# Layer 1's query rows normalised in the feed-forward stage, its queries made of split half-precision parts

### Which function is being tuned?

```python
x = x + jnp.tanh(g_xattn[0]) * _L0_xattn_ref(_layernorm(x), ctx, ctx, mask_1x1xSxS2, ...)
x = x + jnp.tanh(g_ffn[0]) * _L0_ffn_ref(_layernorm(x), k0, k1, k2, s0, s1, s2)   # 256 -> 1024 -> 1024 -> 256
x = x + jnp.tanh(g_xattn[1]) * _L1_xattn_ref(_layernorm(x), ctx, ctx, mask_BxSxS2, Wq, Wk, Wv, Wo, bo)
x = x + jnp.tanh(g_ffn[1]) * _L1_ffn_ref(_layernorm(x), Wr, W1, W2)               # 8 experts
# in _L1_xattn_ref: Q = einsum('btd,ed->bte', query, Wq); softmax(Q K / 4 under the mask) V, 16 heads
```

### What does the change do?

Layer 1's queries get a class of their own, NormedQueries. The feed-forward stage measures each finished group y on VectorE in the step after next (between hidden tiles 2 and 6), takes the root on ScalarE, normalises y in place and GpSimd stores it so; x_and_bias stays as it was. The query stage loads these rows, turns them, splits them into high and low half-precision parts, and makes three half-precision products with the split weights in place of one full-precision product. In each of its steps the turn of group p comes before the products of group p-1, not behind them. The weights Wq of layer 1 are split in the setup. The wait for the end of the feed-forward stage, and VectorE's memsets behind it, move from before the queries into attention step 1.

```diff
@@ setup
-            "wq": [sb(f"wq{n}", [P, KC, D], F32) for n in range(2)],
+            "wq": [sb("wq0", [P, KC, D], F32), [sb(f"wq1_{part}", [P, KC, D], F16) for part in ("high", "low")]],
-            act.wait_ge(raw_loaded, 64)
+            act.wait_ge(raw_loaded, 80)
@@ queries of layer 1
+class NormedQueries:
+    def sync(self, sp, s):
+        if s < NG:
+            if s > 1:
+                sp.wait_ge(self.turned, KC * (s - 1))
+            sp.wait_ge(self.ffn.stored[s % 2], 16 * (s // 2 + 1))
+            sp.dma_start(self.xg[s % 2][:, :, :], self.x_rows[s]).then_inc(self.x_loaded[s % 2], 16)
...
+    def vector(self, dve, s):
+        p, q = s - 1, s - 2
+        if 0 <= p < NG:
+            for c in range(KC):
+                dve.wait_ge(self.xt_high_ready, KC * p + c + 1)
+                dve.tensor_tensor(self.xt_low[p % 2][:, c, :], self.turn_bank[p % 2][c][:, 0:GT],
+                                  self.xt_high[p % 2][:, c, :], ALU.subtract).then_inc(self.xt_ready, 1)
+        if 0 <= q < NG:
...
+                dve.scalar_tensor_tensor(out=self.low[q % 2][:, c, :], in0=self.q_bank(q, c)[:, 0:GT], scalar=1 / W_SCALE,
...
+    def tensor(self, pe, s):
+        p, q = s - 1, s - 2
+        if 0 <= p < NG:
+            pe.wait_ge(self.x_loaded[p % 2], 16 * (p // 2 + 1))
...
+                    last = pe.transpose(self.turn_bank[p % 2][c][:, b * S:(b + 1) * S],
+                                        self.xg[p % 2][:, b, c * P:(c + 1) * P], self.m["ident"][0:S, 0:S])
+                last.then_inc(self.turned, 1)
+        if 0 <= q < NG:
+            if q == 0:
+
+                pe.wait_ge(self.ffn.y_ready, G * NG)
+            pe.wait_ge(self.xt_ready, KC * (q + 1))
+            high, low = self.m["wq"][1]
+            for j in range(KC):
+
+                wait(pe, self.low_ready, KC * q + j - 2)
+                for c in range(KC):
+                    for n, (w, part) in enumerate(((high, self.xt_high), (high, self.xt_low), (low, self.xt_high))):
+                        last = pe.matmul(self.q_bank(q, j)[:, 0:GT], w[:, c, j * P:(j + 1) * P], part[q % 2][:, c, :],
+                                         start=c == 0 and n == 0, stop=c == KC - 1 and n == 2)
+                last.then_inc(self.q_ready, 1)
@@ attention: sync
+        def leave_ffn():
+            sp.wait_ge(ffn.y_ready, G * NG)
+            for n in range(2):
+                sp.wait_ge(ffn.stored[n], 16 * NG // 2)
+                sp.wait_ge(ffn.based_stored[n], 16 * NG // 2)
+            sp.dma_start(wr[:, :, :], router.rearrange("(c p) e -> p c e", p=P)).then_inc(wr_loaded, 16)
...
+            if layer and s.value == 1:
+                leave_ffn()
@@ attention: vector (prepare holds the waits for the stores and the memsets that stood at the start)
+            if layer and s.value == 1:
+                prepare()
...
-        run_quads(3, B + LAG, dve, ORDER[done:], queries.vector, body, low_beside)
+        run_quads(3, B + LAG, dve, ORDER[done + 1:] if layer else ORDER, queries.vector, body, low_beside)
@@ feed-forward: gpsimd
-                pool.dma_start(take(out_rows, p.value), y[p.slot][:, :, :]).then_inc(stored[p.slot], 16)
                 pool.wait_ge(y_based_ready, G * (p.value + 1))
                 pool.dma_start(take(based_rows, p.value), xg[p.slot][:, :, :]).then_inc(based_stored[p.slot], 16)
-
-        for s in range(NG + 1):
+            t = s.back(2)
+            if t.exists(NG):
+                pool.wait_ge(y_normed, t.value + 1)
+                pool.dma_start(take(out_rows, t.value), y[t.slot][:, :, :]).then_inc(stored[t.slot], 16)
+
+        for s in range(NG + 2):
@@ feed-forward: vector
+        def measure_y(t):
+            for b in range(G):
+                dve.wait_ge(y_ready, G * t.value + b + 1)
+                last = dve.bn_stats(y_stats[:, b, :], y[t.slot][:, b, :])
+            last.then_inc(y_measured, 1)
...
+        def scale_y(t):
+            dve.wait_ge(y_dev_ready, t.value + 1)
+            dve.reciprocal(y_scale[:, :], y_dev[:, :]).then_inc(y_scaled, 1)
...
+        def norm_y(t, half):
...
+            for b in range(2 * half, 2 * half + 2):
+                last = dve.tensor_scalar(y[t.slot][:, b, :], y[t.slot][:, b, :], y_mean_var[:, b, 0:1],
+                                         y_scale[:, b:b + 1], ALU.subtract, ALU.mult)
...
+                if t.exists(NG):
+                    if z == 2:
+                        measure_y(t)
+                    if z == 4:
+                        scale_y(t)
+                    if z in (5, 6):
+                        norm_y(t, z - 5)
...
+        last = Step((NG - 1) // 2, (NG - 1) % 2)
+        after.queries.vector(dve, 1)
+        measure_y(last)
+        after.queries.vector(dve, 2)
+        scale_y(last)
+        norm_y(last, 0)
+        norm_y(last, 1)
@@ feed-forward: scalar
+        def root_y(t):
+            act.wait_ge(y_measured, 2 * t.value + 2)
+            act.activation(y_dev[:, :], y_mean_var[:, :, 1], ACT.Sqrt, bias=m["eps"][0:S, :]).then_inc(y_dev_ready, 1)
...
+                if t.exists(NG) and z == 3:
+                    root_y(t)
```

More of the change, by code:

```diff
@@ L46 @@
 LARGEST = 3.0e38
-FFN_SIZE, EARLY_SIZE, SPARE_SIZE = 91520, 55552, 16384
+FFN_SIZE, EARLY_SIZE, SPARE_SIZE = 91712, 47488, 16384
 CTX_SIZE = 24448
@@ L228, in sem @@
             return sems.new(name)
-        raw = {(w, n): ctx.enter_context(nc.sbuf_tensor(f"raw_w{w}{n}", [P, KC, D], F32)) for w in "kv" for n in range(2)}
+        raw = {(w, n): ctx.enter_context(nc.sbuf_tensor(f"raw_w{w}{n}", [P, KC, D], F32)) for w, n in (("k", 0), ("k", 1), ("v", 0), ("v", 1), ("q", 1))}
         k_in = [ctx.enter_context(nc.sbuf_tensor(f"k{n}_in", [P, *shape], U8))
@@ L260, in _ @@
                 for n, name in enumerate((f"L0_xattn_w_{w}", f"L1_xattn_W{w}")):
-                    dst = raw[w, n] if w in "kv" else m["w" + w][n]
-                    sp.dma_start(dst[:, :, :], chunked(a[name])).then_inc(raw_loaded if w in "kv" else weights_loaded, 16)
+                    dst = raw[w, n] if (w, n) in raw else m["w" + w][n]
+                    sp.dma_start(dst[:, :, :], chunked(a[name])).then_inc(raw_loaded if (w, n) in raw else weights_loaded, 16)
             for n, b in enumerate((a["L0_xattn_b_o"], a["L1_xattn_bo"])):
@@ L266, in _ @@
             sp.wait_ge(cleared, 1)
-            sp.wait_ge(weights_loaded, 96)
+            sp.wait_ge(weights_loaded, 80)
         @block.gpsimd
@@ L317, in _ @@
             dve.tensor_scalar(w[2][:, :, :], k_in[2][:, :, :], 2.0, -1.0, ALU.mult, ALU.add)
-            dve.wait_ge(weights_loaded, 96)
+            dve.wait_ge(weights_loaded, 80)
             for n in range(2):
@@ L343, with __init__ @@
 class Queries:
-    def __init__(self, m, layer, x_in, mask, q_split, sb, sem, ffn):
-        self.m, self.layer, self.mask, self.ffn = m, layer, mask, ffn
+    def __init__(self, m, x_in, mask, q_split, sb, sem):
+        self.m, self.mask = m, mask
         self.xg = [sb(f"xg{n}", [S, G, D], F32) for n in range(2)]
-        if not layer:
-            self.mask_in, self.mask_f = sb("mask_in", [S, S2], I32), sb("mask_f", [S, S2], F32)
-            self.seen = sb("seen", [S, 2], F32)
+        self.mask_in, self.mask_f = sb("mask_in", [S, S2], I32), sb("mask_f", [S, S2], F32)
+        self.seen = sb("seen", [S, 2], F32)
         self.stats, self.mean_var = sb("stats_q", [S, G, 6], F32), sb("mean_var_q", [S, G, 2], F32)
@@ L381, in sync @@
                 sp.wait_ge(self.xn_ready, s - 1)
-            if self.layer:
-                sp.wait_ge(self.ffn.stored[s % 2], 16 * (s // 2 + 1))
             sp.dma_start(self.xg[s % 2][:, :, :], self.x_rows[s]).then_inc(self.x_loaded[s % 2], 16)
@@ L415, in vector @@
             dve.wait_ge(self.scaled, 2 * p + 1)
-            seen_all = of_group(self.m["seen"], p) if self.layer else self.seen[:, 0:1].to_broadcast([S, G])
+            seen_all = self.seen[:, 0:1].to_broadcast([S, G])
             dve.tensor_tensor(self.scale[:, :], self.scale[:, :], seen_all, ALU.mult).then_inc(self.scaled, 1)
@@ L440, in vector @@
             last.then_inc(self.var_ready, 1)
-        if s == 0 and not self.layer:
+        if s == 0:
             self.keep_mask(dve)
@@ L473, in tensor @@
             pe.wait_ge(self.xt_ready, KC * (q + 1))
-            if not self.layer and q == 1:
+            if q == 1:
                 pe.wait_ge(self.kept, 1)
-            if self.layer and q == 0:
-                pe.wait_ge(self.ffn.y_ready, G * NG)
             for j in range(KC):
@@ L482, in tensor @@
                 for c in range(KC):
-                    last = pe.matmul(self.q_bank(q, j)[:, 0:GT], self.m["wq"][self.layer][:, c, j * P:(j + 1) * P],
+                    last = pe.matmul(self.q_bank(q, j)[:, 0:GT], self.m["wq"][0][:, c, j * P:(j + 1) * P],
                                      self.xt[q % 2][:, c, :], start=c == 0, stop=c == KC - 1)
@@ L487, in tensor @@
             pe.wait_ge(self.xn_ready, p + 1)
```

(138 more changed lines are left out.)

### What did one profiled run look like?

The page is one execution under the profiler, slowest core; times in us unless marked ns, Lnnn a source line. Parts: engine busy times, 40 slices in busy tenths (PEclk is TensorE's granted clock), DMA queues, the critical chain, the costliest instruction groups (busy, mean ns, idle before and its releaser), DMA issues.

```text
span 1643.8 us, 40785 instructions
## 1 busy us (share of the span) xinstructions
PE 1475.2 (90%) x15371; PEld 1073.2 (65%) x15371; DVE 1068.0 (65%) x3571; ACT 817.9 (50%) x1907; POOL 904.2 (55%) x976
## 2 busy tenths in 40 slices
PE   0889999999998598999996879999999999659994
PEld 0457777777776265666664457777777777547773
DVE  5777777777775344555555767777777777436661
ACT  3456666666665222222222456766667666524441
POOL 0077777777776111211111267778888888743441
PEclk9999999999999699999998999999999999879997
DMA  5764445444440252222324855555666664144430
GB/s 152 193 143 103 107 102 107 103 103 103 104 87 19 58 160 79 76 75 75 84 89 121 205 105 111 118 114 112 113 128 117 117 109 95 45 152 153 145 101 8
DMA packets 215627, 176.39 MB, mean 107 GB/s; under 512 B 70154, under 2 KB 207823, under 8 KB 215432
## 3 DMA queue, kind: packets, MB, share of 16 engines
q1 hardware_dynamic: 208776, 160.35, 42.5%
q0 software_dynamic: 6656, 13.45, 2.8%
HBM read 95.86 MB, written 44.82 MB: 86 GB/s over the span
## 4 chain that ended last, share of the span: by engine, by line
PE 54%; DMA 5%; POOL 2%; DVE 2%; issue 1%; ACT 1%; SPq 1%; POOLq 0%; DVEq 0%; ACTq 0%
PE bank L1753 14%; PE bank L1941 5%; PE bank L1927 5%; PE bank L1002 4%; PE bank L1032 4%; PE bank L938 4%; PE bank L959 4%; PE bank L1050 3%; PE bank L1764 3%; DMA q_stack_a<-max_t_a 3%; PE bank L1028 1%; PE bank L1081 1%; DMA x_and_bias<-xg_f 1%; PE bank L1058 1%; PE bank L483 1%
## 5 line engine op out<-in xcount | busy, mean ns | idle before, releaser
L1186 ACT ACTIVATE probs_a<-bank 125x448 f32<-125x448 f32 x768 | 384.6, 540 | 19.0 <-PE bank L1032 9.7
L810 POOL TENSOR_TENSOR probs_a<-probs_a,mask_keep 125x448 int32<-125x448 int32 x256 | 285.1, 1136 | 92.8 <-ACT probs_a L1186 92.6
L1367 DVE CUSTOM_DVE_ANT_0 masked_scores_a<-bank,mask_add_a 112x375 bf16<-112x375 f32 x512 | 262.7, 547 | 111.7 <-PE bank L1002 111.5
L810 POOL TENSOR_TENSOR probs_a<-probs_a,keep_a 125x448 int32<-125x448 int32 x256 | 286.0, 1135 | 69.2 <-ACT probs_a L1186 67.3
L1367 DVE CUSTOM_DVE_ANT_0 masked_scores_a<-bank,mask_add 112x375 bf16<-112x375 f32 x512 | 260.8, 550 | 70.3 <-PE bank L1002 66.7
L1002 PE MATMUL bank<-k_stack_a,q_stack_a 96*128 96x375 f16 x1024 | 291.8, 325 | 5.8 <-DVE row_max_a L1367 4.6
L1032 PE MATMUL bank<-q_stack_a,k_stack_a 97*128 97x224 f16 x1536 | 253.3, 260 | 8.8 <-DMA q_stack_a<-max_t_a 7.8
L875 POOL TENSOR_TENSOR ctx_low_a<-ctx_in_a,ctx_high_a 128x375 f16<-128x375 f32 x128 | 113.1, 904 | 162.1 <-ACT ctx_high_a L1164 162.0
L1032 PEld LDWEIGHTS bank<-q_stack_a,k_stack_a 97*128 97x128 f16 x1536 | 146.7, 98 | 69.2 <-DMA q_stack_a<-max_t_a 9.3
L1753 PE MATMUL bank<-h0h_f,ffn_w 128*128 128x448 f16 x512 | 181.6, 355 | 0.0
L1753 PE MATMUL bank<-h0l_f,ffn_w 128*128 128x448 f16 x512 | 181.4, 354 | 0.0
(11 more groups left out here) (213 smaller groups left out, 3198.2 us busy)
## 6 DMA issues: line engine op xcount, KB each, us to landing
k_stack_a<-k_high_a SPq DMA_DIRECT2D x256, 96.0 KB, 3.9
ctx_in_a<-in_ctx_dram SPq DMA_DIRECT2D x64, 375.0 KB, 3.6
w_in_e<-in_L_ffn_W_dram SPq DMA_DIRECT2D x14, 1024.0 KB, 8.5
k_stack_a<-k_low_a SPq DMA_DIRECT2D x128, 96.0 KB, 4.0
q_stack_a<-q_split SPq DMA_DIRECT2D x128, 84.0 KB, 3.5
q_split<-high_a SPq DMA_DIRECT2D x32, 224.0 KB, 3.7
mask_in_f<-in_mask_BxSxS_if_dram SPq DMA_DIRECT2D x8, 656.2 KB, 6.3
mask_keep<-keep_f SPq DMA_DIRECT2D x8, 656.2 KB
```

What stands on the lines that cost most here:

```text
L810: pool.tensor_tensor(bits, bits, cols, ALU.mult).then_inc(masked, 1)
L1186: act.activation(probs[:, i, :], score_bank[i % 3][0:CK, 0:GT], ACT.Exp, scale=DK ** -0.5).then_inc(exped, 1)
L1367: dve.tensor_tensor_reduce(masked_scores[:, use_of[x.value, h] % 3, :], bank_of(x, h)[0:S, 0:S2], mask_add[x.four][:, 0:S2], 1.0, -LARGEST ...
```

### How fast was the old version?

| what | value |
|---|---|
| median of three runs | 1645.32 us (1645.32 to 1648.41) |
| the profiled execution's own time | 1645.61 us |
| its span | 1643.8 us |
| PE, PEld, DVE, ACT, POOL busy | 1475.2, 1073.2, 1068.0, 817.9, 904.2 us |
| 840 to 850 us: PE, DVE, ACT busy, DMA share | 10.00, 6.47, 4.49 us, 0.63 |
| 880 to 890 us: the same | 1.43, 4.45, 1.05 us, 0.49 |
| 900 to 910 us: the same | 6.76, 6.06, 3.93 us, 0.99 |
| 940 to 960 us: the same | 12.37, 12.23, 7.30 us, 0.74 |

### What did the forecast say?

It took TensorE to bound layer 0's feed-forward stage and a chain without such a bound to set the handover. 13.5 - 10 + 1 gave +4.5 us, so 1650 us, range 1636 to 1661 us.

### What happened to the run time?

Run time stayed within half a per cent, down by 0.28%.

The changed kernel took 1642.93 us (median of 9 runs, 1640.41 to 1647.38) where the kernel before took 1648.34 beside it (9 runs): ratio 0.9972, 95% interval 0.9959 to 0.9985. It is faster, by some three to five microseconds. The page of the profiled execution, first part: busy time, share of the span, instructions.

A forecast was written before the change was run, and what follows sets the result against it.

The forecast's parts named there:

- extra waits in the feed-forward stage: Layer 0's feed-forward stage: normalising groups there leaves TensorE waiting some 1.9 us a step, in seven steps, +13.5 us.
- a shorter handover: From the last feed-forward row to the last query product, a 59 us chain: the gain was put at 10 us.
- a longer setup: Setup: the extra weight split costs about 1 us.
- ScalarE's root: Feed-forward stage: the root waits for the statistics, stands before the next activation and adds to the same wait; no separate size.
- shorter products: Handover: a group's 3.02 us of full-precision products becomes twelve at 0.19 us, 2.3 us.
- less VectorE work: Handover: VectorE's share of a group falls from about 5 us to about 2.5.
- the last group's later store: End of the feed-forward stage: stored some 8 us behind the last row; the attention's memories wait for it.

### Why was the prediction wrong?

It forecast 1650 us from 1645, slower; the kernel is 0.16 to 0.28% faster. The kinds of cost were named rightly: extra waits in the feed-forward stage, a shorter handover, a longer setup. Their sizes were off, and the sign with them. (Seven times 1.9 us is 13.3, not 13.5; the 10 us of the handover and the 1 us of the setup were put down without a sum.) In the table the measured values are means of two traces of either kernel (for the kernel before, its own and one with its early tiles 192 bytes higher, whose ratio was 1.0005).

| term of the sum | predicted | measured |
|---|---|---|
| feed-forward stage | +13.5 us | +6.0 us (842.6 to 848.5) |
| handover | -10 us | -6.5 us (75.4 to 68.9) |
| setup | +1 us | +1.6 us (34.7 to 36.3) |
| attention of layer 1 and the rest | 0 | about -3 us, open |

- **The step that failed is the cost of the feed-forward stage, seven steps with 1.9 us of waiting each.** In each step VectorE got 3.6 us more to do between the first-layer tiles, and TensorE waits for what VectorE doesn't make up. Six of the steps cost 1.48 us: VectorE made up 0.9 us where the sum left 0.4, and its lead covered 1.2 us where the sum had 1.3. The first of the seven was taken for one like the others, and it isn't. It waits for a load that waits for the store of x_and_bias (the copy of y with layer 1's bias), and that store runs beside a 3.6 MB transfer that clears the experts' rows. The change no longer issues the store of y ahead of x_and_bias, which took 8.85 us in place of 10.93; TensorE waited 2.6 us in place of 6.0, its granted clock behind that wait was 0.86 in place of 0.72, and the step became 2.8 us shorter (47.40 to 44.58 us). The prediction read one steady step and multiplied it; the first one had another bound. Six times 1.48 less 2.8 is 6.1 us. That it is the order of the two stores is read from the traces (10.14 to 10.93 us in three kernels with y first, 8.85 to 9.04 in five without); no run changed the order alone.
- **That the wait comes from VectorE's work between the first-layer tiles was right.** With the normalisation moved to the second layer's tiles alone, where VectorE has gaps, the six steps take 38.71 us again, 8.9 us less together. The kernel takes 1634.6 us, 8 to 10 us less than the change (ratio 0.9923 where the change has 0.9972 and 0.9984). That ScalarE's root adds to the wait shows too: in each step VectorE stands idle for 0.29 us, for the ScalarE tile behind the root.
- **The handover was judged too well, and for a part of the wrong reasons.** The prediction credited shorter products and less VectorE work, and charged the last group's later store, which holds the attention's memories. With full-precision products alone put back the kernel took 1643.5 us (0.9992 against 0.9984), so the split is worth a microsecond or so, and the intervals don't tell it from nothing. What the prediction did not count is that the loads of the groups 2 to 4, and the work on them, no longer stand behind the wait for the stage's last stores. Group 2's load starts 2.0 us after the last feed-forward row; before the change it was 7.6 us, and with the waits put back into the changed kernel 12.5 us. With them put back the handover takes 76.5 us, no less than before, and the kernel 1650.2 us (1.0027), 7 us more than the change at 0.9984. With the waits alone moved in the kernel before, the handover is 73.0 us in one trace, so the 68.9 us need the rest of the change as well. Which part of the rest does it (less VectorE work, turns ahead of products, the split), no run tells apart.
- **The attention behind the handover was taken as fixed.** In the first pair of traces it was 4.9 us shorter. Two executions of the same instructions differ by 3.4 us there (465.4 and 462.0), so a part is chance; three of the five traces of kernels in the changed order show 460.5 us, so a part may be due to the change. No run settles it.

The errors of the two large terms, 7.5 us too much in the feed-forward stage and 3.5 us too much gain in the handover, cancel in part. The four measured terms sum to -2 us where the runs show -3 to -5, so single traces don't place the last few microseconds.

The main cause of the measured outcome: the waits for the end of the feed-forward stage, moved from before the queries into attention step 1. With them alone in the kernel before, the time falls to 0.9970 (0.9954 to 0.9986) of it; without them alone, the changed kernel is slower than before (1.0027). So without the moved waits the rest of the change costs 0.27%, or 4 us; with them it brings nothing that the intervals show (0.9972 and 0.9984 against 0.9970). What it takes above all is the normalisation between the first-layer tiles of the feed-forward stage, 8.9 us in six steps.

### What carries over to other kernels?

Where a stage hands over to the next, look first at which waits stand ahead of work that doesn't need them: moving waits behind independent work was worth as much here as the whole change that held it. Work put into a stage that another engine bounds is free only in the stretches where its own engine has gaps; look for the tile, not the stage average (VectorE was busy for 22.0 of the 40 us from 640 to 680 us before the change, and had no gap between the first-layer tiles; with the same work moved to the second layer's tiles the kernel took 1634.6 us). And check the first and second step of a pipelined stage by themselves before multiplying a steady step: they can have another bound.

### What did the runs show of the hardware?

A transfer's time depends on what else is under way. The row-maximum transfer moves 1.8 KB and took 5.26 to 7.69 us at the end of the handover in these traces, behind query and key transfers, and 3.88 to 5.72 us where the chain of the kernels before and after shows it later in the attention. In the first pair of traces it was issued 1.5 us earlier after the change, took 1.5 us longer and landed at the same time. The store of x_and_bias (4 x 112 x 256 numbers of 4 bytes, 459 KB) took 3.65 to 3.73 us where it was issued ahead of a second store, 5.05 to 5.19 us behind one, and 8.85 or 10.93 us beside the 3.6 MB transfer. The Trainium skill (DMA: Bandwidth & Descriptors, Anatomy of one DMA — SWDGE (gpsimd) path) fits 2.0 us and the bytes at 436 GB/s; an estimate by that page is 3.1 us for this store, and the shortest in any of the traces is 3.63 us.

TensorE's granted clock in the handover was 1.00 from 880 to 890 us, 0.66 from 900 to 910 and again 0.66 from 940 to 960, with TensorE idle between transfers (it waited 5.06 us for the row maxima before 953.28). These are means over its two levels, 1.2 and 2.4 GHz (0.5 and 1.0); the same twelve products took 3.97 us while it was down and 2.27 us at the full clock.

VectorE's consecutive instructions overlap a little: an h0l_f tile is shown with 0.62 us, but with work waiting the next instruction starts 0.53 to 0.55 us after it.
